# GpSimd's gathers for the expert tiles moved ahead of the wait for the accumulation, indices copied four tiles at once

### Which function is being tuned?

```python
x = _layernorm(x + attention(x, ...))
# experts, for each e of 8; combine holds the softmax of the two largest router logits, 0 for the others
h = _layernorm(x, ln_g[e], ln_b[e])
h = gelu(h @ w1[e] + b1[e])          # 256 -> 1024
h = h @ w2[e] + b2[e]                # 1024 -> 256
out = out + combine[..., e:e + 1] * h
x = _layernorm(x + out)
```

### Which lines change?

GpSimd's order in step n becomes: gathers of tile n + 3, wait for the landing of accumulation n - 1, accumulation of tile n. Indices are copied for four tiles with one instruction, into two buffers taken in turn, right after an accumulation has been issued; a gather no longer has a copy and a wait for it directly ahead. The loop's body holds 8 tiles instead of 4, so that 31 step bodies are laid down in the program instead of 15. The data buffers xg and part stay four deep. The other engines change only in how they count buffers.

```diff
-    GB = 4
-    FAR = GB - 1
+    GB = 8
+    XB = 4
+    FAR = XB - 1
...
-        cur = [sb(f"cur{i}", [P, 3], I32) for i in range(GB)]
-        xg = [sb(f"xg{i}", [P, D], F32) for i in range(GB)]
-        part = [sb(f"part{i}", [P, 1], F32) for i in range(GB)]
+        cur = [sb(f"cur{i}", [P, XB, 3], I32) for i in range(GB // XB)]
+        xg = [sb(f"xg{i}", [P, D], F32) for i in range(XB)]
+        part = [sb(f"part{i}", [P, 1], F32) for i in range(XB)]
...
+            def take_routes(n, i, tiles=XB):
+
+                nc.gpsimd.tensor_copy(cur[i][:, 0:tiles, :], routes[:, bass.ds(n, tiles), :]).then_inc(cur_ready, 1)
+
             def gather(n, q):
-
-                nc.gpsimd.tensor_copy(cur[q][:], routes[:, bass.ds(n, 1), :].rearrange("p o f -> p (o f)")
-                                      ).then_inc(cur_ready, 1)
-                pool.wait_ge(cur_ready, n + 1)
-                pool.sem_inc(gate, 1)
-                nc.gpsimd.indirect_dma_start(xg[q][:], None, xhd,
-                                             bass.IndirectOffsetOnAxis(ap=cur[q][:, 0:1], axis=0)
-                                             ).then_inc(xg_loaded[q], 16)
-                nc.gpsimd.indirect_dma_start(part[q][:], None, combd,
-                                             bass.IndirectOffsetOnAxis(ap=cur[q][:, 2:3], axis=0)
-                                             ).then_inc(part_loaded[q], 16)
+                i, j = q // XB % 2, q % XB
+                nc.gpsimd.indirect_dma_start(xg[j][:], None, xhd,
+                                             bass.IndirectOffsetOnAxis(ap=cur[i][:, j, 0:1], axis=0)
+                                             ).then_inc(xg_loaded[j], 16)
+                nc.gpsimd.indirect_dma_start(part[j][:], None, combd,
+                                             bass.IndirectOffsetOnAxis(ap=cur[i][:, j, 2:3], axis=0)
+                                             ).then_inc(part_loaded[j], 16)
 
             def step(n, it, q, left):
-                if not isinstance(n, int) or n > 0:
-                    pool.wait_ge(added, 16 * n)
                 if left >= FAR:
                     if not isinstance(n, int) or n > 0:
                         pool.wait_ge(turned, n)
                     pool.wait_ge(ys_ready, n + 2)
+                    if q % XB == XB - FAR:
+                        pool.wait_ge(cur_ready, it + 2)
                     pool.sem_inc(gate, 1)
                     gather(n + FAR, (q + FAR) % GB)
+                if not isinstance(n, int) or n > 0:
+                    pool.wait_ge(added, 16 * n)
                 pool.wait_ge(ys_ready, n + 3)
                 pool.sem_inc(gate, 1)
-                nc.gpsimd.indirect_dma_start(x1d, bass.IndirectOffsetOnAxis(ap=cur[q][:, 1:2], axis=0),
+                nc.gpsimd.indirect_dma_start(x1d, bass.IndirectOffsetOnAxis(ap=cur[q // XB][:, q % XB, 1:2], axis=0),
                                              ys[q % 2][:], None, compute_op=ALU.add).then_inc(added, 16)
-
+                if q % XB == 0 and left >= XB:
+                    take_routes(n + XB, (q // XB + 1) % 2)
+
+            take_routes(0, 0)
+            pool.wait_ge(cur_ready, 1)
+            pool.sem_inc(gate, 1)
             for n in range(FAR):
                 gather(n, n)
             run(pool, step)
```

More of the change, by code:

```diff
@@ L1154, in stage_experts @@
          ys_ready, added, w1_ready) = (sem("e_" + n) for n in names)
-        xg_loaded = [sem(f"e_xg_loaded{i}") for i in range(GB)]
-        part_loaded = [sem(f"e_part_loaded{i}") for i in range(GB)]
+        xg_loaded = [sem(f"e_xg_loaded{i}") for i in range(XB)]
+        part_loaded = [sem(f"e_part_loaded{i}") for i in range(XB)]
         block = ctx.enter_context(nc.Block())
@@ L1161, in run @@
             for n in range(GB):
-                step(n, 0, n, GB)
+                step(n, n // XB, n, GB)
             rounds = (USED - 2 * GB) // GB
@@ L1165, in run @@
                 for q in range(GB):
-                    step(GB * it + GB + q, it + 1, q, GB)
+                    step(GB * it + GB + q, GB // XB * (it + 1) + q // XB, q, GB)
             for n in range(GB * rounds + GB, USED):
-                step(n, n // GB, n % GB, min(GB, USED - 1 - n))
+                step(n, n // XB, n % GB, min(GB, USED - 1 - n))
         def owner(eng, tile):
@@ L1235, in step @@
                 if left >= 2:
-                    turn_rows(n + 2, it + (q + 2) // GB, (q + 2) % GB)
+                    turn_rows(n + 2, it + (q % XB + 2) // XB, (q + 2) % XB)
                 e = owner(pe, n)
@@ L1264, in weigh @@
             def weigh(n, it, q):
-                act.wait_ge(part_loaded[q], 16 * (it + 1))
+                act.wait_ge(part_loaded[q % XB], 16 * (it + 1))
                 act.wait_ge(y_ready, n + 3)
@@ L1268, in weigh @@
                     act.wait_ge(added, 16 * (n - 1))
-                nc.scalar.activation(ys[q % 2][:], y[q % 2][:], ACT.Copy, scale=part[q][:, 0:1]).then_inc(ys_ready, 1)
+                nc.scalar.activation(ys[q % 2][:], y[q % 2][:], ACT.Copy, scale=part[q % XB][:, 0:1]).then_inc(ys_ready, 1)
             def step(n, it, q, left):
```

### What does the profiler show before the change?

The page is one execution under the profiler, slowest core; times in us unless marked ns, Lnnn a source line. Parts: engine busy times, 40 slices in busy tenths (PEclk is TensorE's granted clock), DMA queues, the critical chain, the costliest instruction groups (busy, mean ns, idle before and its releaser), DMA issues. The chain is left out here.

```text
span 3624.2 us, 85609 instructions
## 1 busy us (share of the span) xinstructions
PE 3197.4 (88%) x29393; PEld 1472.8 (41%) x29394; DVE 2872.5 (79%) x3275; ACT 2515.0 (69%) x4642; POOL 464.3 (13%) x625
## 2 busy tenths in 40 slices
PE   7849999999999999999999999999954549899994
PEld 3413333333333333333333333333324438788884
DVE  2269999999999999999999999999967763333334
ACT  3309998998998999899899899989941102222221
POOL 0010000000000000000000000000013214555553
PEclk9959999999999999999999999999976759999997
DMA  4520101011011010110101101011044331211113
GB/s 114 122 52 8 26 11 26 15 21 26 11 26 26 11 26 11 26 22 15 26 11 26 29 8 28 8 26 26 10 152 183 143 137 28 32 31 32 31 31 110
DMA packets 100684, 154.20 MB, mean 43 GB/s; under 512 B 22488, under 2 KB 71432, under 8 KB 97484
## 3 DMA queue, kind: packets, MB, share of 16 engines
q1 hardware_dynamic: 84396, 130.44, 13.9%
q0 software_dynamic: 15904, 18.66, 3.3%
HBM read 92.81 MB, written 56.24 MB: 41 GB/s over the span
## 5 line engine op out<-in xcount | busy, mean ns | idle before, releaser
L544 DVE TENSOR_REDUCE half_max<-scores 128x2 f32<-128x1024 f32 x2096 | 2389.9, 1223 | 89.0 <-PE scores L447 85.2
L518 ACT ACTIVATE probs<-bank 128x512 f32<-128x512 f32 x4104 | 2230.5, 596 | 218.7 <-PE bank L466 140.1
L498 PE MATMUL bank<-probs,V 128*32 128x256 f32 x16384 | 1322.9, 395 | 69.8 <-ACT probs L518 39.3
L447 PE MATMUL scores<-K,Q 48*128 48x512 f16 x4192 | 834.0, 395 | 50.5 <-DVE half_max L544 24.7
L466 PE MATMUL bank<-Q,K 50*128 50x512 f16 x4104 | 800.5, 382 | 1.6 <-ACT probs L518 1.5
L447 PEld LDWEIGHTS scores<-K,Q 48*128 48x128 f16 x4192 | 201.4, 93 | 943.7 <-DVE half_max L544 735.9
L498 PEld LDWEIGHTS bank<-probs,V 128*32 128x32 f32 x16384 | 323.7, 108 | 631.2 <-issue 546.3
L466 PEld LDWEIGHTS bank<-Q,K 50*128 50x128 f16 x4104 | 375.6, 94 | 122.4 <-ACT probs L518 11.2
L417 POOL TENSOR_SCALAR max_parts<-row_max 128x16 f16<-128x16 f32 x65 | 16.5, 253 | 2167.6 <-DVE row_max L550 2167.6
L1241 PE MATMUL py<-W,h 128*128 x1136 | 267.7, 390 | 23.7 <-issue 21.7
L1226 PE MATMUL pre<-xgT,w 128*128 128x128 f32 x2272 | 270.9, 278 | 4.3 <-ACT xgT L1256 4.2
(11 more groups left out here) (170 smaller groups left out, 1148.5 us busy)
## 6 DMA issues: line engine op xcount, KB each, us to landing
heads<-attended SPq DMA_DIRECT2D x5, 4096.0 KB, 12.9
attended<-att SPq DMA_DIRECT2D x64, 256.0 KB, 2.5
W<-in_L_ffn_w_dram SPq DMA_DIRECT2D x16, 1024.0 KB, 11.6
Q<-q_parts SPq DMA_DIRECT2D x96, 128.0 KB, 5.2
K<-k_parts SPq DMA_DIRECT2D x96, 128.0 KB, 5.6
q_parts<-parts SPq DMA_DIRECT2D x64, 128.0 KB, 2.4
k_parts<-parts SPq DMA_DIRECT2D x64, 128.0 KB, 2.4
join_x<-in_L_attn_x_dram SPq DMA_DIRECT2D x5, 1024.0 KB, 15.2
```

The lines of the kernel that those rows point to most:

```text
L447: mm = nc.tensor.matmul(scores[:, b, h, :], Q[p][r, c, up, t * P:(t + 1) * P], K[p][r, up, kc * TC:(kc + 1) * TC], start=True, stop=True)
L498: mm = nc.tensor.matmul(banks[att_bank[s // KB]][32 * u:32 * u + 32, q], V[wp][:, wk, u // 2, :], probs[:, 4 * s % RING + u, q], start=(wk ...
L518: nc.scalar.activation(probs[:, i % RING, :], banks[tile_bank[i]][:], ACT.Exp, scale=SCALE).then_inc(exp_done, 1)
L544: nc.vector.tensor_reduce(half_max[lc % 2][:, :, up, t, kc], scores[:, b], AX.X, ALU.max).then_inc(max_done[b], 1)
```

### How fast was the old version?

| | |
|---|---|
| median of 3 runs | 3619.79 us (3613.99 to 3620.6) |
| profiled execution | 3626.04 us, its span 3624.2 us |
| PE busy over the span | 3197.4 us (88%) |
| DVE, ACT busy | 2872.5 us (79%), 2515.0 us (69%) |
| POOL busy | 464.3 us (13%) |
| mean granted TensorE clock | 0.939 of full speed |

### Did it help?

Change in run time: -2.1%.

| | before | after |
|---|---|---|
| median | 3618.97 us (4 runs, 3613.99 to 3620.6) | 3540.45 us (4 runs, 3536.64 to 3545.21) |
| ratio | | 0.9786, 95% interval 0.9774 to 0.9799 |
| span of the profiled execution | 3624.2 us | 3534.9 us |
| first to last accumulation issued (x<-ys) | 2998.10 to 3582.98 us: 584.9 us | 2989.7 to 3493.8 us: 504.1 us |

The kernel is 78.5 us faster, where 44 us were forecast. From the first to the last accumulation the trace after is 80.8 us shorter, which is the whole gain: divided by 70 intervals, a tile took 8.36 us and takes 7.20 us. The last three intervals have no gathers in them and took 18.9 and 18.8 us together, before and after; over the first 67, which are the steady state, a tile took 8.45 us (2998.10 to 3564.04 us) and takes 7.24 us (2989.72 to 3475.08 us).

A forecast was written before the change was run, and what follows sets the result against it. GpSimd's serial loop, 8.3 us a tile, was taken to bound the experts' stage. TensorE's idle time scaled to 52 us, less 9 us kept, gave 3620 - 44 = 3576 us, stated as 3575 us, 8 in 10 between 3561 and 3592 us.

The forecast's parts named there:

- GpSimd's round sets the pace before: Experts' stage: GpSimd's serial loop of copy, landing, two gathers and accumulation takes about 8.3 us a tile, above TensorE's work.
- after the change TensorE sets the pace, and the landing has room: GpSimd's round falls to 5.1 us; even a landing 2 us longer beside the gathers keeps it under TensorE's 7.66 us.
- The longer program: Instruction supply for 31 step bodies: at most a few microseconds; stalls plus slower landing would give 3630 us, chance slower 0.03.
- with no wait a tile takes TensorE 7.66 us: TensorE, from one start of the first matmuls to the next, 3306.97 to 3314.63 us, taken as its pace without waits.
- The gain summed from idle times, 44.1 us in 500 us: TensorE's idle time for gathered rows, 24.5 us, plus ahead of the second matmuls, 19.6 us; 52 us over 71 tiles.
- a short gap ahead of W2: TensorE ahead of the second matmuls: a gap of 0.1 to 0.15 us a tile stays, some 9 us in all.
- what the copies cost: GpSimd's index copy of 0.18 us and 0.8 us from there to the gather, removed in three rounds of four.

### Why the direction was right and the size was wrong

**The main cause.** Before, GpSimd's work on a tile was a closed round: issue the accumulation into x1, wait until it has landed, copy the indices, gather twice, issue the next accumulation. It took 8.45 us a tile (the first 67 intervals between accumulations; 8.36 us over all 70), more than TensorE's own 7.25 us. The change lets the gathers go out while the accumulation lands, and TensorE sets the pace: 7.24 us a tile (7.20 us over all 70). That is 80.8 us in all, beside 78.5 us between the medians (3618.97 to 3540.45 us). Moving the wait for the landing behind the gathers, in a loop of 8 but with each tile's copy left, gave 3539.12 us beside 3621.32 us, the whole gain. Copying for four tiles at once with the wait left ahead of the gathers gave 3589.75 us beside 3621.32 us, 31.6 us: that round took 7.99 us and was still closed. The two gains don't add up, because once the wait is moved TensorE sets the pace, whatever GpSimd still saves.

**Right: GpSimd's round sets the pace before.** The prediction added the parts to 8.3 us; 8.45 us were measured. With the gathers five tiles ahead but still behind the landing, TensorE lacked nothing for its transposes, and after the extra lead was used up, the round was still 8.36 us (3602.39 us in all, beside 3621.32 us). It is the round, not how early the rows come, that counts.

**Right: after the change TensorE sets the pace, and the landing has room.** The accumulation lands 3.9 us after its issue by the median in both kernels (at most 4.8 and 5.2 us), so the gathers beside it cost it nothing that shows in the median, and GpSimd is idle for about 3 us a tile. Its own work on a tile was put at 5.1 us and comes to about 4.5 us, 7.24 us less the 2.8 us that it waits for ys. The longer program costs nothing that shows either: the loop of 8 alone took 3616.3 us beside 3621.32 us, and with the change, where TensorE has no slack to hide a cost in, a tile takes the same 7.25 us as the fastest tiles of the kernel before.

**Wrong: "with no wait a tile takes TensorE 7.66 us".** This is the step that failed, and the sum of the gain in the next paragraph failed with it, for the same reason: both took what the trace shows as idle for all that a wait costs. The prediction took that tile because the trace showed no wait ahead of its transposes. But TensorE's queue had stood at that wait until just before, as the time of what stands behind it in the queue tells. Behind it stands the load of the register that tells the expert, which the matmuls with W2 need. In two tiles of before, and then in one of after, TensorE's sequencer shows that load at:

```profile
L1171 PEldq TENSOR_LOAD <-owner_i x1: 300/300/300, 3310.2 to 3310.2; - x1
...
L1171 PEldq TENSOR_LOAD <-owner_i x1: 302/302/302, 3319.2 to 3319.2; - x1
```

```profile
L1172 PEldq TENSOR_LOAD <-owner_i x1: 303/303/303, 3206.7 to 3206.7; - x1
```

(Columns: ns min/median/max, first and last start in us.) The transposes and the matmuls with W2 of the first of these tiles:

```profile
3310.54 0.38 PE L1218 MATMUL e_xT<-ident,xg 128*128 128x128 f32 x2
3311.08 3.71 PE L1241 MATMUL py<-W,h 128*128 x16 [0.16 <-issue]
```

Before, it started at 3310.2 us with transposes at 3310.54, and in a tile with a visible wait at 3319.2 us with transposes at 3319.05: its 0.30 us, and the register work up to 0.6 us behind its start, were exposed. Over all tiles the load started 0.05 us ahead of the transposes by the median. After, that median is 1.66 us: in the tile shown it ran at 3206.7 us, 1.65 us ahead of the transposes at 3208.35, hidden under the matmuls with w1. So W2 follows the transposes by 0.22 us instead of 0.54 to 0.98 us, and w1 follows W2 by 3.46 us instead of 3.55 us. A tile without any wait takes 7.25 us, not 7.66 us. The trace of the kernel before held such tiles: in six of its tiles, besides one at the start, W2 follows the transposes by 0.22 us, and each of the six takes 7.24 to 7.25 us. One of them, whose register load started at 3108.5 us, 1.0 us ahead of its transposes:

```profile
3105.94 3.73 PE L1226 MATMUL pre<-xgT,w 128*128 128x128 f32 x32
3109.51 0.38 PE L1218 MATMUL e_xT<-ident,xg 128*128 128x128 f32 x2
3109.73 3.62 PE L1241 MATMUL py<-W,h 128*128 x16
3113.18 3.73 PE L1226 MATMUL pre<-xgT,w 128*128 128x128 f32 x32
```

The run with only this load moved ahead of the transposes, in the kernel before, confirms whose gap it was: the idle time ahead of W2 fell from 23.2 to 0.0 us.
**Wrong: the gain summed from idle times, 44.1 us in 500 us.** The prediction scaled these to 52 us for the stage and kept back 9 us for a short gap ahead of W2. From the first matmul with w1 to the last with W2, TensorE took 604.0 us before (2975.9 to 3579.9 us) and 523.0 us after (2967.7 to 3490.7 us), 81.0 us less for the same matmuls. Its idle time in that stretch fell from 55.5 to 3.1 us, by 52.4 us, so the scaled sum was right for what it summed. Keeping 9 us back was wrong: the gap ahead of W2 went altogether. And the sum put at nothing what the trace counts as busy time, which fell too, from 548.6 to 519.9 us, by 28.6 us. Windows of 3050 to 3150 us, before and after; columns: stretch, length, busy (and count) of PE, PEld, DVE, ACT, POOL, then PEclk, DMA share, GB/s:

```profile
3050.00:3150.00 100.00, 91.26 (x608) 83.03 (x608) 34.78 (x37) 27.24 (x48) 52.53 (x47) 1.00 0.20 30
```

```profile
3050.00:3150.00 100.00, 100.00 (x692) 94.30 (x692) 39.60 (x42) 31.66 (x56) 50.52 (x45) 1.00 0.23 37
```

Matmuls in 100 us rose by 13.8% (608 to 692), at a granted clock of 1.00 in both, while the busy time of PE rose by only 9.6%. The end of each group is a tail that the next group overlaps when it is ready: after, groups of 3.73, 0.38 and 3.62 us, 7.73 us of busy time, fit into 7.25 us. With a wait behind it, the tail counts as work. (The ends of matmuls are modelled in this profile, so the tail is no measured length; the pace, taken from starts, doesn't hang on it.) Loss a tile by pace: 8.45 - 7.24 = 1.21 us; by the idle rows: 44.1 us / 59 tiles = 0.75 us. The busy time of the weight loads, 83.03 to 94.30 us, rose by 13.6%, as the work did. The Trainium skill, in "Perfetto Trace Analysis", section "Identifying the Most-Contended Engine", calls matmul busy time a poor measure of how close a kernel is to its roofline, and names the busy share of weight loads as one of two better ones. These rows agree that the weight loads follow the work and the matmuls' busy time doesn't.

**Mis-sized: what the copies cost.** The prediction took them and their waits as about 1 us of the round in three tiles of four. With the indices copied for four tiles at once and the order left as it was, the gather started 4.70 us after the accumulation instead of 5.09 us, and a tile took 7.99 us, 0.46 us less than before. That error stayed without effect, as GpSimd had 3 us to spare once the order was changed.

**How the terms miss.** Forecast: 44 us. By the traces 52.4 us of idle time and 28.6 us of busy time went, together 81.0 us. The difference of the two paces that the prediction had in hand, 8.3 - 7.66 us over 71 tiles, gives 45 us, close to the forecast; so this second way would not have warned, as the tile of 7.66 us carries the same error. With the measured paces it is (8.45 - 7.24) x 67 = 81 us.

### What carries over to other kernels?

When one engine's loop is closed through the landing of a DMA, add up that round and compare it with the other engines' work on a tile; the gain of opening it is the difference of these paces. The sum of the idle rows was too low here, 52 us of 81 us. Issue what doesn't depend on the landing before waiting for it; running further ahead behind the same wait gives its lead once and no more. For the pace of an engine that would be free of a wait, don't take a tile that merely shows none. Compare many tiles and take the shortest that recurs (here 7.25 us, six times before the change), and look at whether its queue stood at the wait until just before, and at the short gaps behind it.

### What did the runs show that was not expected?

- A gather that meets VectorE's copy of w1 (1.23 us) takes longer. Before, 48 of the 71 gathers of rows overlapped such a copy and took 1.44 us on average, the others 1.00 us; 35 of the 71 gathers of shares took 1.62 us, the others 0.95 us. After, in step with TensorE, both gathers start when no such copy runs and take 1011 and 951 ns on average; with the indices copied for four tiles and the order left alone they took 1160 and 1451 ns. The Trainium skill, in "SBUF — State Buffer", section "SBUF: two separate sides", says that GpSimd can't write a DMA's descriptors while VectorE runs such a float32 copy. The rows agree in kind: in that run the gather at 3307.01 us took 1.89 us and the copy of w1 ran from 3307.55 to 3308.78 us. After the change it is the accumulation that overlaps the copy, in 66 of 71 tiles; it is seldom much longer for it (1.69 us on average, 2.09 us at 3214.35 us with the copy from 3213.72 us), and GpSimd has time to spare there. No run isolates how much of the round this was; by the averages it is an estimated 0.6 us of the 8.45 us. Alone it doesn't explain what the change gained: without it the round would still be about 7.8 us, above TensorE's 7.25 us, and with it GpSimd would still have over 2 us to spare after the change.
- An index copy of three columns takes 0.18 us on GpSimd when it stands after a landed accumulation, and 0.78 us by the record when it is issued right behind one, as in the run with the wait moved and each tile's copy left.
- What a register load of 0.3 us costs on TensorE depends on what is ahead of it in the queue: it ran hidden, 1.65 us ahead of the transposes, or in the open behind a wait.
